# Another order of pieces in a gather and interaction tower on eight cores

**Profile.** One profiled execution on the slowest core, in us unless ns is written; L12 is line 12 of the kernel. 1 busy time (PEld: TensorE's weight loads), 2 busy tenths in 40 slices (PEclk: granted clock), 3 DMA queues, 4 the chain that ended last, 5 costly groups with the idle time before them and its releaser, 6 DMA issues.

```text
span 227.5 us, 2242 instructions; the slowest of 8 cores (220.2 to 227.5 us)
## 1 busy us (share of the span) xinstructions
PE 187.9 (83%) x755; PEld 137.5 (60%) x755; DVE 156.5 (69%) x145; ACT 91.9 (40%) x103; POOL 137.1 (60%) x73
## 2 busy tenths in 40 slices
PE   0936886995898630099999999999999999999976
PEld 0725675884755520054566687676776778878755
DVE  0204515799759850029987799999998989999720
ACT  4302546140216500020550917746745476485321
POOL 5754315999257334800393686976996898989000
PEclk9995967999589995559999999999999999999997
DMA  5661771020911492120000039300000000000000
GB/s 93 183 145 15 190 186 14 12 55 20 215 10 15 65 204 38 9 57 0 1 3 0 0 86 234 122 0 1 0 0 3 0 0 0 0 0 3 0 0 0
DMA packets 9606, 11.26 MB, mean 49 GB/s; under 512 B 6834, under 2 KB 7691, under 8 KB 9084
## 3 DMA queue, kind: packets, MB, share of 16 engines
q1 hardware_dynamic: 7610, 8.05, 15.3%
q10 hardware_dynamic: 706, 2.75, 4.5%
q0 software_dynamic: 1280, 0.33, 2.2%
HBM read 9.79 MB, written 0.29 MB: 44 GB/s over the span
## 4 chain that ended last, share of the span: by engine, by line
PE 51%; DMA 26%; POOL 15%; issue 4%; ACT 2%; DVE 0%; POOLq 0%; ACTq 0%
DMA gathered<-table,idx 25%; PE z L595 16%; PE z L615 8%; PE z L606 7%; PE z L607 7%; POOL gathered L497 6%; POOL w_lo L517 5%; POOL lo L505 4%; PE right L561 3%; PE z L626 3%; PE z L627 3%; PE z L636 3%; PE half_prod L665 2%; DMA ids_sb<-ids_bases 1%; PE z L648 1%
## 5 line engine op out<-in xcount | busy, mean ns | idle before, releaser
L505 POOL TENSOR_TENSOR lo<-prod,hi 128x1536 fp32r<-128x1536 f32 (+1 forms) x26 | 85.3, 3298 | 32.9 <-ACT hi L859 26.5
L736 DVE TENSOR_TENSOR prod<-x_spread,right 128x1536 f32<-128x1536 f32 (+1 forms) x48 | 74.3, 1572 | 11.7 <-PE z L595 9.9
L595 PE MATMUL z<-prod,w_sb 128*128 128x256 f32 (+3 forms) x192 | 74.8, 530 | 3.6 <-DVE prod L736 1.9
L859 ACT CAST hi<-prod 128x1536 fp32r<-128x1536 f32 (+1 forms) x30 | 41.2, 1377 | 58.7 <-DVE prod L736 58.5
L497 POOL DMA_INDIRECT gathered<-table,idx x40 | 39.4, 985 | 40.3 <-DMA gathered<-table,idx 33.5
L595 PEld LDWEIGHTS z<-prod,w_sb 128*128 128x128 f32 (+1 forms) x192 | 39.3, 209 | 23.1 <-issue 14.1
L615 PE MATMUL z<-lo,w_hi 128*128 128x512 f32 (+1 forms) x101 | 29.3, 411 | 14.2 <-POOL lo L505 14.1
L606 PE MATMUL z<-hi,w_lo 128*128 128x512 f32 (+1 forms) x101 | 36.5, 373 | 1.1 <-issue 0.6
L736 DVE TENSOR_TENSOR prod<-x_left,right 117x512 f32<-117x512 f32 (+1 forms) x29 | 18.7, 666 | 25.9 <-POOL lo L505 15.8
L607 PE MATMUL z<-hi,w_hi 128*128 128x512 f32 (+1 forms) x101 | 35.0, 358 | 0.0
L561 PE MATMUL right<-x_parts,select 104*117 104x512 f32 (+3 forms) x75 | 30.5, 468 | 4.0 <-DVE prod L736 3.8
(11 more groups left out here) (58 smaller groups left out, 136.3 us busy)
## 6 DMA issues: line engine op xcount, KB each, us to landing
x_spread<-x_dram SPq DMA_DIRECT2D x3, 1280.0 KB, 8.5
w_sb<-w1s ACTq DMA_DIRECT2D x2, 640.0 KB, 4.6
x_spread<-w2s ACTq DMA_DIRECT2D x1, 1280.0 KB, 9.7
wt_sb<-wt SPq DMA_DIRECT2D x2, 512.0 KB, 9.2
x_left<-x_rows SPq DMA_DIRECT2D x3, 234.0 KB
gathered<-table,idx POOLq DMA_INDIRECT x40, 2.9
x_rows<-gathered SPq DMA_DIRECT2D x40, 8.0 KB
x_spread<-x_dram SPq DMA_DIRECT2D x1, 640.0 KB, 12.1
```

The lines of the kernel that those rows point to most:

```text
L505: nc.gpsimd.tensor_tensor(lo[:, n % LOWS, 0:width], prod[:, FULL_NO[e] % RING, 0:width], hi[:, n % HIGHS, 0:width], ALU.subtract).then_inc ...
L595: mm = nc.tensor.matmul(bank(t, layer), w, prod[0:rows, FULL_NO[e] % RING, k * cols:(k + 1) * cols], **flags(step, k == 0, c == chunks[-1]))
L736: nc.vector.tensor_tensor(shaped(prod[0:rows, n % RING, 0:width], e), left, r, ALU.mult).then_inc(made, 1)
L859: nc.scalar.copy(hi[:, n % HIGHS, 0:width], prod[:, FULL_NO[e] % RING, 0:width]).then_inc(hi_made, 1)
```

**Timings so far.**

| | us |
|---|---|
| time, median of 3 runs | 227.8 (227.48 to 230.01) |
| the profiled execution's own time | 229.65 |
| its span on the slowest core (core 6) | 227.5 |
| spans of the other cores | 220.2 to 222.7 |
| TensorE busy | 187.9 (83%) |
| VectorE busy | 156.5 (69%) |
| GpSimd busy | 137.1 (60%) |
| ScalarE busy | 91.9 (40%) |

**Task.**

```python
e = jnp.stack([tbl_0[ids[:, 0]], ..., tbl_38[ids[:, 38]]], axis=1)   # 1024 x 39 x 16, float32
x0 = xk = e
for idx, (W, b) in enumerate([(w0, b0), (w1, b1), (w2, b2)]):
    z = jnp.einsum('bhd,bkd,hks->bsd', x0, xk, W) + b[None, :, None]  # s = 128; k = 39, then 64, 64
    z = jax.nn.relu(z)
    if idx != n_layers - 1:
        xk = z[:, :64, :]
        direct.append(z[:, 64:, :])
    else:
        direct.append(z)
z = jnp.sum(jnp.concatenate(direct, axis=1), axis=-1)                # 1024 x 256
h = jnp.concatenate([z, dense_ctx], axis=1)
h = jnp.maximum(h @ W_top1 + b_top1, 0.0)
h = jnp.maximum(h @ W_top2 + b_top2, 0.0)
return h @ W_top3
```

**Patch.** The order of the pieces and their kinds are new, and with them the tables that place the smaller work. The two `w_lo` subtractions are placed apart: that of layer 1 stays on GpSimd, after gather 16 in place of 20; that of layer 2 goes to VectorE, seven entries behind its `w_hi`. The first half of w1 is asked for after the high part of tile 0's rows, the second after seven gathers in place of five. w2's load waits for ten gathers, as before.

```diff
 STAGES = {
-    (0, 0): (-36.5, 1.25), (0, 1): (26.5, 1.25), (0, 2): (49, 0.25), (1, 0): (-16.5, 2.5),
-    (1, 1): (36.5, 1.75), (1, 2): (70, 0.5), (2, 0): (44.5, 0.25), (2, 1): (59.5, 1.25), (2, 2): (84, 0.5),
-    (3, 0): (58, 0.25), (3, 1): (76.5, 1.25), (3, 2): (124, 1), (4, 0): (67, 1), (4, 1): (95, 3.5),
-    (4, 2): (131, 2.25),
+    (0, 0): (-24.5, 0.75), (0, 1): (17.5, 0.5), (0, 2): (82, 0.25), (1, 0): (-7, 1.5), (1, 1): (49.5, 3),
+    (1, 2): (118, 1), (2, 0): (77.5, 0.25), (2, 1): (113.5, 1), (2, 2): (155.5, 2.5), (3, 0): (90, 0.75),
+    (3, 1): (148.5, 1.25), (3, 2): (188, 3.25), (4, 0): (126.5, 0.75), (4, 1): (162.5, 3.25),
+    (4, 2): (214.5, 4.75),
 }
 KINDS = {
-    (0, 1): "WWWW", (0, 2): "DVPV", (1, 1): "WDWD", (1, 2): "PVPP", (2, 1): "WWPPWVPW", (2, 2): "PPPVPVPW",
-    (3, 1): "PVPPWVWW", (3, 2): "PVPVPVPW", (4, 1): "PPWWPVPW", (4, 2): "PVPVPVDV",
+    (0, 1): "WVDW", (0, 2): "DDDD", (1, 1): "DWWW", (1, 2): "PPDD", (2, 1): "WPWPWWWP", (2, 2): "PPPPPVPV",
+    (3, 1): "WWPVWPWV", (3, 2): "PVPVPVPW", (4, 1): "WWPWPWPW", (4, 2): "PVPVPDDW",
 }
...
-SPLIT_AHEAD = {1: 1, 2: 3, 3: 1, 4: 5}
+SPLIT_AHEAD = {1: 1, 2: 0, 3: 1, 4: 3}
...
-LOW_LAG = 2
+LOW_LAG = 1
...
-HIGH_WEIGHTS_AT = {1: FIRST_OF[0, 1] + 1, 2: FIRST_OF[1, 1]}
-LOW_WEIGHTS_AFTER = {1: 20, 2: 22}
+HIGH_WEIGHTS_LAG = {1: -2, 2: -3}
+HIGH_WEIGHTS_AT = {1: FIRST_OF[0, 1] + HIGH_WEIGHTS_LAG[1], 2: FIRST_OF[1, 1] + HIGH_WEIGHTS_LAG[2]}
+LOW_WEIGHTS_AFTER = {1: 16, 2: 24}
+BY_VECTOR = {1: 0, 2: 1}
+LOW_WEIGHTS_LAG = {1: 37, 2: 7}
+LOW_WEIGHTS_AT = {layer: HIGH_WEIGHTS_AT[layer] + LOW_WEIGHTS_LAG[layer] for layer in (1, 2)}
...
-FETCHES_EACH = 3
+FETCHES_EACH = 2
+W2_AFTER = 10
+W1_AFTER = 7
...
-                        if n == LOW_WEIGHTS_AFTER[layer] - 1:
-                            pool.wait_ge(hi_weights, layer)
+                        if not BY_VECTOR[layer] and n == LOW_WEIGHTS_AFTER[layer] - 1:
+                            pool.wait_ge(hi_weights[layer], 1)
...
+                for layer in (1, 2):
+                    if BY_VECTOR[layer] and n == LOW_WEIGHTS_AT[layer]:
+                        dve.wait_ge(hi_weights[layer], 1)
+                        nc.vector.tensor_tensor(w_lo[layer][:], (w1_sb[:], w2_staged)[layer - 1], w_hi[layer][:],
+                                                ALU.subtract).then_inc(lo_weights[layer], 1)
...
-            act.wait_ge(w0_landed, 32)
-            act.dma_start(w1_sb[:, 0:half], w1s[:, 0:half]).then_inc(w1_landed, 16)
-            act.wait_ge(fetched[fetches(0) - 1], 16)
-            act.dma_start(w1_sb[:, half:CHUNKS], w1s[:, half:CHUNKS]).then_inc(w1_landed, 16)
             act.wait_ge(bias_landed, 16)
             act.wait_ge(parts_cleared, 1)
             x0_hi(0)
+            act.dma_start(w1_sb[:, 0:half], w1s[:, 0:half]).then_inc(w1_landed, 16)
+            act.wait_ge(fetched[W1_AFTER - 1], 16)
+            act.dma_start(w1_sb[:, half:CHUNKS], w1s[:, half:CHUNKS]).then_inc(w1_landed, 16)
             copy_left(0)
             copy_groups()
-            act.wait_ge(fetched[FIRST_FETCH[2] - 1], 16)
+            act.wait_ge(fetched[W2_AFTER - 1], 16)
             act.dma_start(w2_staged, w2s).then_inc(w2_staged_landed, 16)
```

More of the change, by code:

```diff
@@ L156 @@
 LEAVE_LAG = {
-    (0, 0): 6, (0, 1): 3, (0, 2): 0, (1, 0): 2, (1, 1): 6, (1, 2): 4, (2, 0): 2, (2, 1): 3, (2, 2): 4,
-    (3, 0): 4, (3, 1): 3, (3, 2): 2, (4, 0): 4, (4, 1): 4, (4, 2): 0,
+    (0, 0): 0, (0, 1): 2, (0, 2): 2, (1, 0): 9, (1, 1): 4, (1, 2): 7, (2, 0): 2, (2, 1): 3, (2, 2): 3,
+    (3, 0): 5, (3, 1): 3, (3, 2): 4, (4, 0): 4, (4, 1): 4, (4, 2): 4,
 }
 X_LOW_LAG = {
-    (0, 0): 3, (0, 1): 4, (0, 2): 1, (1, 0): 0, (1, 1): 2, (1, 2): 7, (2, 0): 1, (2, 1): 5, (2, 2): 7,
-    (3, 0): 5, (3, 1): 4, (3, 2): 0, (4, 0): 2, (4, 1): 1, (4, 2): 18,
+    (0, 0): 13, (0, 1): 6, (0, 2): 1, (1, 0): 0, (1, 1): 5, (1, 2): 11, (2, 0): 0, (2, 1): 5, (2, 2): 9,
+    (3, 0): 3, (3, 1): 2, (3, 2): 11, (4, 0): 4, (4, 1): 1, (4, 2): 19,
 }
 TURN = {
-    (0, 0): 1, (0, 1): 1, (0, 2): 3, (1, 0): 1, (1, 1): 2, (1, 2): 8, (2, 0): 4, (2, 1): 3, (2, 2): 5,
-    (3, 0): 0, (3, 1): 2, (3, 2): 10, (4, 0): 8, (4, 1): 0, (4, 2): 7,
+    (0, 0): 1, (0, 1): 1, (0, 2): 0, (1, 0): 0, (1, 1): 4, (1, 2): 7, (2, 0): 5, (2, 1): 1, (2, 2): 24,
+    (3, 0): 1, (3, 1): 7, (3, 2): 4, (4, 0): 0, (4, 1): 1, (4, 2): 11,
 }
-SPLIT_AHEAD = {1: 1, 2: 3, 3: 1, 4: 5}
+SPLIT_AHEAD = {1: 1, 2: 0, 3: 1, 4: 3}
 AHEAD = {
-    (0, 0): 26, (0, 1): 1, (0, 2): 5, (1, 0): 3, (1, 1): 6, (1, 2): 17, (2, 0): 3, (2, 1): 4, (2, 2): 4,
-    (3, 0): 4, (3, 1): 6, (3, 2): 4, (4, 0): 3, (4, 1): 4, (4, 2): 3,
+    (0, 0): 28, (0, 1): 2, (0, 2): 6, (1, 0): 3, (1, 1): 1, (1, 2): 22, (2, 0): 3, (2, 1): 3, (2, 2): 5,
+    (3, 0): 3, (3, 1): 4, (3, 2): 7, (4, 0): 3, (4, 1): 5, (4, 2): 3,
 }
-LOW_LAG = 2
+LOW_LAG = 1
 SUM_LAG = 5
@@ L336, in build @@
         w2_landed = sem("w2_landed")
-        hi_weights = sem("hi_weights")
+        hi_weights = [None] + [sem(f"hi_weights{layer}") for layer in (1, 2)]
         lo_weights = [None] + [sem(f"lo_weights{layer}") for layer in (1, 2)]
@@ L913, in hi_weight @@
                     act.wait_ge(w2_staged_landed, 16)
-                nc.scalar.copy(w_hi[layer][:], (w1_sb[:], w2_staged)[layer - 1]).then_inc(hi_weights, 1)
+                nc.scalar.copy(w_hi[layer][:], (w1_sb[:], w2_staged)[layer - 1]).then_inc(hi_weights[layer], 1)
             def copy_left(t):
```

**Effect.** The kernel now needs 4.9% less time.

| | before | after |
|---|---|---|
| time, us | 228.4 (median of 4) | 217.65 and 217.84 |
| ratio to before, 95% interval | | 0.951 (0.940 to 0.962) |
| the same, measured once more on another chip | 227.9 (median of 7) | 216.51 and 218.12; ratio 0.955 (0.948 to 0.962) |
| span of the slowest core | 227.5 | 215.7 |
| median of the eight cores' spans | 221.5 | 210.9 |

The change takes off 4.9%, some 11 us.

The account below looks back on a forecast made before the run. It took GpSimd's gathers and first lo to pace the start up to 92 us, and a full TensorE to bound from 105 us; 227.8 - 13 - 4 + 2.3 = 213.1 us, range 205 to 222.

Parts of the forecast that it names:

- main cause: Tile 0, layer 2: TensorE reaches a P piece near 82 us and waits 14.1 us for GpSimd's lo, behind 40 gathers.
- three terms: Filling TensorE's hole, -13 us; gathers ending sooner with w_lo of layer 2 on VectorE, -4; more W chunks later, +2.3.
- 13 us foretold: Before TensorE's first wait for GpSimd's lo: seven chunks 6.0 us, two W pieces 5.2, spreading some 2, filling 14.1 us.
- The failed step: GpSimd's gathers: w_lo of layer 2 on VectorE ends them up to 5.65 us sooner, tile 3's rows too; counted as 4.
- way to slower: Late w1 makes GpSimd wait for w_hi, gathers behind it; start slips over 10 us, 231 us; slower by over 1%: 0.07.
- 4 foretold: Gain in us counted for w_lo of layer 2 moved to VectorE; the late w1 load had no term in the sum.
- More W pieces late, +2.3 us: Later pieces: about eleven more chunks as W, four passes for three, 0.215 us each, adding 2.3 us.
- TensorE full behind 105 us: From 105 us on TensorE is full, so what is saved before that shows at the end.

**Why the prediction was right on the time, and where its terms were off.**

It said 213 us, 205 to 222, and faster; measured were 217.7 and 217.3 us, ratios 0.951 and 0.955. It had the main cause, but one of its three terms was wrong in its mechanism, and a cost stood in no term. That the sum came near is in part luck: the two side moves, `w_lo` to VectorE and the late load of w1, offset each other.

**Main cause: a TensorE wait for GpSimd's first subtraction, queued behind all 40 gathers.** The claim was that a P piece of tile 0, layer 2, holds TensorE until GpSimd has issued its last gather, and that kinds which need no GpSimd subtraction there, with other work behind them, fill the hole. This is shown both ways. Before the change TensorE waited 14.1 us there on the slowest core. With the one letter P turned into D in the kernel before, the time fell from 226.6 to 218.1 us (ratio 0.963, 0.958 to 0.968). With that piece as P again in the changed kernel, and two D pieces beside it as V, it rose to 228.6 us (1.011, 1.005 to 1.017), and TensorE again waited for GpSimd's lo on five of eight cores, 10.0 us on the slowest. That letter alone gives 8.4 us of the change's 10 to 11.

**Size of that term: 13 us foretold, 8.4 measured for the letter.** The 14.1 us of waiting were those of the slowest core; the other seven waited 4.7 to 12.6 us, mean of all eight 11.2. And the hole did not close whole: with the letter alone TensorE was busy 22.2 of the 25 us from 80 to 105 us, as a mean of the cores (13.5 before, 24.5 with the whole change), and from 50 to 110 us it waited 2.5 to 5.0 us on each core for ScalarE's high parts.

**The failed step: with the `w_lo` of layer 2 on VectorE "the gather ends up to 5.65 us sooner, tile 3's rows too; I count 4".** Neither came about. The last gather started at 90.7 us as a mean of the cores, against 88.6 before, and the high part of tile 3's rows at 76.8 against 73.8. Nor were the rows what was waited for there: ScalarE had no idle time before the high part of tile 3's rows on seven of the eight cores of the changed kernel.

The move is worth something all the same, by another way. With `w_lo` back on GpSimd the changed kernel took 221.6 and 222.6 us, a ratio of 0.980 in place of 0.951 to 0.955, though its last gather even started sooner, at 87.8 us. While GpSimd makes `w_lo`, a VectorE subtraction of two SBUF tensors beside it is held up: on core 6 it took 6.16 us in place of 1.76. TensorE waited for it, and then ran 20 matmuls in 7.51 us, at a granted clock of 0.62, in place of 4.48 at 1.00. That is 7.2 us, against 7.5 between the spans of this core. The kernel before has the same stall on every core (4.1 to 6.6 us for a subtraction that takes 0.7 to 1.2 alone), and the prediction did not have it.

**The cost that stood in no term: w1 loaded later.** The prediction had it only in its way to slower, as a slip of over 10 us. It is no new hole, but it costs 2.5 to 3.3 us by the ratios: with the load where it was before, the changed kernel took 214.2 us, ratio 0.940 (0.931 to 0.949). Both halves of w1 and then w2 are asked for while tile 1's gathers and rows are under way, and the high part of tile 1's rows, which ScalarE does wait for (6.3 to 10.8 us idle on seven of eight cores), started at 27.7 us in place of 23.8.

**Both side moves together: 4 foretold, about nothing measured.** With both put back, so that order and kinds alone were left, the median core took 211.4 us as a mean of the runs, against 211.5 in the changed kernel. The move of `w_lo` gained 4.5 us by that measure (6.3 with w1 loaded late), the late load of w1 cost 4.6.

**More W pieces late, +2.3 us.** Not measured by itself. TensorE's total busy time fell from 184.6 to 182.4 us as a mean of the cores, but part of that is clock: the granted clock from 80 to 105 us was 0.66 on the slowest core, with the idle hole in it, and is now 0.93. The Trainium skill, "TensorE: Matmul & The Clock Gate" (Part 1), has the array's clock gated by how busy the array has lately been, and the trace agrees with these two numbers.

**TensorE full behind 105 us.** Held: 25.00 of 25 and 30.00 of 30 us in the stretches from 105 to 160 us. So what TensorE has left to do behind 105 us (113.3 us before, 102.7 after, 98.0 with w1 loaded as before, means of the cores) lines up with the end: median core spans 221.5, 210.9 and 206.4 us.

**What stays open.** The worth of the new order by itself: with both side moves put back the median core took 211.4 us as a mean of the runs, 2.1 us less than the kernel before with the one letter changed (213.5 us, on another chip); in the time of the slowest core it is not settled. With the P put back in the changed kernel three of eight cores showed no wait for GpSimd's lo and were as slow as the others, which leaves their cause open. And the way by which `w_lo` on GpSimd costs time was read on core 6; on the other cores only the held-up subtraction was.

**What to carry to other kernels.**

Where one queue holds long issue work (40 gathers here, to 92 us) and also a step that another engine waits for, look for the first instruction behind it that somebody needs: giving that single one to another engine took off 3.7% here, with no other change of order. Once that wait is gone ask anew what sets the next start; here it was not the last gather, but on the core that was followed a VectorE subtraction that GpSimd's held up. Where a step starts later than before, look whether its engine was idle ahead of it: without idle time it was not its input that came late. A large weight load put beside a latency-bound chain of small transfers is paid for in that chain: "needed later" doesn't mean "best loaded later". Ask all cores: the wait of 14.1 us on the slowest was 11.2 as a mean of eight.

**What the runs showed of the hardware that was not expected.**

GpSimd's indirect gather takes 0.94 us, but one that starts while VectorE subtracts one SBUF tensor from another lasts until 0.82 us after that subtraction has ended. GpSimd's timeline of the changed kernel, slowest core (start us, us):

```profile
63.76 2.43 POOL L506 DMA_INDIRECT gathered<-table,idx  x1 [1.91 <-DMA gathered<-table,idx]
...
74.47 0.94 POOL L506 DMA_INDIRECT gathered<-table,idx  x1 [2.85 <-DMA gathered<-table,idx]
75.69 2.03 POOL L506 DMA_INDIRECT gathered<-table,idx  x1 [0.27 <-issue]
...
84.06 2.35 POOL L506 DMA_INDIRECT gathered<-table,idx  x1 [0.27 <-issue]
```

and VectorE's beside it:

```profile
62.55 2.83 DVE L823 TENSOR_TENSOR w_lo<-x_spread,w_hi 128x2560 fp32r<-128x2560 f32 x1
...
71.78 2.88 DVE L745 TENSOR_TENSOR prod<-x_spread,right 128x1536 f32<-128x1536 f32 x2 [0.20 <-issue]
75.14 1.76 DVE L764 TENSOR_TENSOR lo<-prod,hi 128x1536 fp32r<-128x1536 f32 x1 [0.47 <-ACT hi L873]
...
83.84 1.75 DVE L764 TENSOR_TENSOR lo<-prod,hi 128x1536 fp32r<-128x1536 f32 x1
```

The gather at 63.76 ends at 66.19, the subtraction at 65.38: 0.81 us. The one at 75.69 ends 0.82 us after the subtraction that ends at 76.90, and the one at 84.06 ends 0.82 us after 85.59. The gather at 74.47 runs beside a product whose one factor (`right`) lies in PSUM, and takes 0.94. Over all eight cores 49 gathers of the changed kernel took over 1.15 us, and all 49 ended 0.81 to 0.83 us after a VectorE instruction with two SBUF inputs, 47 times a subtraction and twice an addition; in the kernel before it was 33 of 33 (0.81 to 0.84 us). A gather that had started ahead of the subtraction stayed at 0.94 to 0.96 us in both, and the subtraction was not held up either: 21 that began during a gather took 1.75 us, as the others of their size.

Against GpSimd's own subtractions it is VectorE that is held up. In the kernel before, on the slowest core, beside the `w_lo` that runs from 49.60 to 55.25 us:

```profile
50.33 6.00 DVE L755 TENSOR_TENSOR lo<-prod,hi 128x1024 fp32r<-128x1024 f32 x1
```

where such a subtraction takes 1.22 us alone. Products with a factor in PSUM are not held up: 143 of 128x1536 that began beside a subtraction by GpSimd took 1.75 us each in the kernel before, and so did the 113 others.

The Trainium skill, "SBUF — State Buffer" (Who interferes with whom), states that a VectorE instruction with two SBUF inputs contends with a GpSimd instruction that reads SBUF, and its section "Summary: rules for kernel authors" that the second one to issue blocks until the first is done. The rows agree for a gather or a VectorE subtraction that starts second, and show it for an indirect gather, which reads its row numbers from SBUF. They do not agree for all: with `w_lo` on GpSimd in the changed kernel, VectorE's subtraction of core 5 started 0.4 us ahead of it by the records and still took 7.64 us, while `w_lo` took its usual 5.6.

So subtractions given to VectorE lengthen the gathers: 43.7 us in 40 gathers against 40.9 before, as means of the cores. No run here shows that this costs time at the end.
